# Column norms as two fp32r products of head and tail instead of one fp32 product

## What was changed

The summed squares are split into a head (fp32r, by ScalarE) and a tail (the rest, by VectorE for batch 0 and GpSimd for batch 1). `column_norms` is two fp32r products, of the head and of the tail, that add up in the same PSUM bank. The matrix of ones becomes fp32r. On ScalarE `upper(0, 0)` stands ahead of `half_norms(0)`, and on TensorE `column_norms(0)` stands behind the gram products of rows 0 to 2 of the last tile instead of ahead of them.

```diff
--- before.py
+++ after.py
@@ -51,6 +51,8 @@
         gram2 = sb("gram2", [P, B, NT, N])
         rank = sb("rank", [P, B, NT, N])
         squares = sb("squares", [P, B, CT, N])
+        sum_head = sb("sum_head", [P, B, N], FP32R)
+        sum_tail = sb("sum_tail", [P, B, N], FP32R)
         norms = sb("norms", [P, B, N])
         top = sb("top", [P, B * NT, KNN])
         left = sb("left", [P, B * NT, N], BF16)
@@ -66,7 +68,7 @@
         t_tail = sb("t_tail", [P, B, NT, D], FP32R)
         ident = sb("ident", [P, P])
         ident_bf = sb("ident_bf", [P, P], BF16)
-        ones = sb("ones", [P, P])
+        ones = sb("ones", [P, P], FP32R)
         taken_bf = sb("taken_bf", [P, P], BF16)
         margin = sb("margin", [P, 1])
         zeros = sb("zeros", [P, N], BF16)
@@ -100,6 +102,8 @@
         squares_ready = [sem(f"squares_ready{b}") for b in range(B)]
         pairs_ready = [sem(f"pairs_ready{b}") for b in range(B)]
         square_sums_ready = [sem(f"square_sums_ready{b}") for b in range(B)]
+        sum_head_ready = [sem(f"sum_head_ready{b}") for b in range(B)]
+        sum_tail_ready = [sem(f"sum_tail_ready{b}") for b in range(B)]
         norms_done = [sem(f"norms_done{b}") for b in range(B)]
         norms_copied = [sem(f"norms_copied{b}") for b in range(B)]
         ve_rank_ready = [sem(f"ve_rank_ready{b}") for b in range(B)]
@@ -138,7 +142,7 @@
 
         @block.gpsimd
         def _(pool):
-            pool.memset(ones[:, :], 1.0).then_inc(consts_ready, 1)
+            pool.memset(ones[:, :].bitcast(FP32), 1.0).then_inc(consts_ready, 1)
             pool.memset(margin[:, :], -MARGIN).then_inc(consts_ready, 1)
             for m in (ident, ident_bf, taken_bf):
                 pool.memset(m[:, :], 0.0).then_inc(const_step, 1)
@@ -158,6 +162,11 @@
                     pool.tensor_tensor(rank[:, b, r, :], rank[:, b, r, :], norms[:, b, :],
                                        ALU.subtract).then_inc(pool_rank_ready[b], 1)
 
+            def sum_tails(b):
+                pool.wait_ge(sum_head_ready[b], 1)
+                pool.tensor_tensor(sum_tail[:, b, :], squares[:, b, 0, :], sum_head[:, b, :].bitcast(FP32),
+                                   ALU.subtract).then_inc(sum_tail_ready[b], 1)
+
             def wt_tails(k):
                 pool.wait_ge(wt_head_ready, k + 1)
                 pool.tensor_tensor(wt_tail[:, k, :, :], wt[:, k, :, :], wt_head[:, k, :, :].bitcast(FP32),
@@ -176,6 +185,7 @@
             add_squares(2, 3, pairs_ready[1])
             pool.wait_ge(pairs_ready[1], 2)
             add_squares(0, 2, square_sums_ready[1])
+            sum_tails(1)
             wt_tails(0)
             first_tails(0)
             first_tails(1)
@@ -203,6 +213,10 @@
                 for r in POOL_ROWS[b]:
                     se.wait_ge(mirror_done[b], r)
                     se.activation(rank[:, b, r, :], gram[b][r][:, :], ACT.Copy).then_inc(row_copied[b], 1)
+
+            def sum_heads(b):
+                se.wait_ge(square_sums_ready[b], 1)
+                se.activation(sum_head[:, b, :], squares[:, b, 0, :], ACT.Copy).then_inc(sum_head_ready[b], 1)
 
             def half_norms(b):
                 se.wait_ge(norms_done[b], 1)
@@ -248,8 +262,9 @@
             square(0, 2)
             square(0, 3)
             xyz_heads(1, range(CT))
+            sum_heads(0)
+            upper(0, 0)
             half_norms(0)
-            upper(0, 0)
             square(1, 0)
             upper(0, 1)
             square(1, 1)
@@ -260,6 +275,7 @@
             first_act_heads(0)
             se.wait_ge(consts_ready, 5)
             mix_copy(0, 0)
+            sum_heads(1)
             first_act(0)
             first_act_heads(1)
             mix_copy(0, 1)
@@ -297,6 +313,11 @@
                 ve.tensor_tensor(squares[:, 0, c, :], squares[:, 0, c, :], squares[:, 0, d, :],
                                  ALU.add).then_inc(out_ready, 1)
 
+            def sum_tails(b):
+                ve.wait_ge(sum_head_ready[b], 1)
+                ve.tensor_tensor(sum_tail[:, b, :], squares[:, b, 0, :], sum_head[:, b, :].bitcast(FP32),
+                                 ALU.subtract).then_inc(sum_tail_ready[b], 1)
+
             def leaky(b, t):
                 ve.scalar_tensor_tensor(act[:, b, t, :], feat[:, b, t, :], SLOPE, feat[:, b, t, :],
                                         ALU.mult, ALU.max).then_inc(act_ready[b], 1)
@@ -358,7 +379,9 @@
             add_squares(2, 3, pairs_ready[0])
             ve.wait_ge(pairs_ready[0], 2)
             add_squares(0, 2, square_sums_ready[0])
-            xyz_tails(1, range(CT))
+            xyz_tails(1, [0, 1])
+            sum_tails(0)
+            xyz_tails(1, [2, 3])
             for r in range(NT):
                 choose(0, r)
             choose(1, 0)
@@ -404,8 +427,10 @@
                 tr.then_inc(mirror_done[b], 1)
 
             def column_norms(b):
-                pe.wait_ge(square_sums_ready[b], 1)
-                pe.matmul(norms_ps[b][:, :], ones[:, :], squares[:, b, 0, :], start=True,
+                pe.wait_ge(sum_head_ready[b], 1)
+                pe.matmul(norms_ps[b][:, :], ones[:, :], sum_head[:, b, :], start=True, stop=False)
+                pe.wait_ge(sum_tail_ready[b], 1)
+                pe.matmul(norms_ps[b][:, :], ones[:, :], sum_tail[:, b, :], start=False,
                           stop=True).then_inc(norms_done[b], 1)
 
             def mix_tile(b, r):
@@ -473,8 +498,8 @@
             gram_tiles(0, 1)
             gram_tiles(0, 2)
             pe.wait_ge(consts_ready, 5)
+            gram_tiles(0, 3, [0, 1, 2])
             column_norms(0)
-            gram_tiles(0, 3, [0, 1, 2])
             mirror(0, 1)
             gram_tiles(0, 3, [3])
             gram_tiles(1, 0, [0])
```

## The program it belongs to

```python
def _knn_indices(xyz, k):
    sq = jnp.sum(xyz * xyz, axis=1)
    d2 = sq[:, :, None] + sq[:, None, :] - 2.0 * jnp.einsum('bdn,bdm->bnm', xyz, xyz)
    _, idx = jax.lax.top_k(-d2, k)
    return idx

idx = _knn_indices(xyz, K)                       # K = 8
idx_t = jnp.transpose(idx, (0, 2, 1))[:, None, :, :]
for i in range(NUM_BLOCKS):                      # 4
    shortcut = points
    p = _lrelu(points)                           # slope 0.01
    g = _group_point(p, idx_t)
    c = jnp.einsum('oi,bin->bon', w_center[i], p)
    gn = jnp.einsum('oi,bikn->bokn', w_neighbor[i], g)
    points = (c + gn.sum(axis=2)) / (K + 1.0) + shortcut
return points

# xyz = ctx_4096 (2, 512, 512), points = x (2, 256, 512), w_center = w_neighbor = fside (2, 256, 256)
```

## The kernel as it stood

| what | value |
|---|---|
| time, median of 3 runs (lowest to highest) | 85.94 us (85.11 to 86.57) |
| profiled execution: its own time, its span | 85.73 us, 83.8 us |
| PE busy | 78.1 us (93%), 487 instructions |
| DVE busy | 60.1 us (72%) |
| ACT busy | 40.8 us (49%) |
| POOL busy | 15.6 us (19%) |
| chain that ended last | PE 87%, ACT 9%, DVE 1%, issue 1% |

### Profiler output for the unedited kernel

One profiled execution on the slowest core, in us unless ns is written; L12 is line 12 of the kernel. 1 busy time (PEld: TensorE's weight loads), 2 busy tenths in 40 slices (PEclk: granted clock), 3 DMA queues, 4 the chain that ended last, 5 costly groups with the idle time before them and its releaser, 6 DMA issues.

```text
span 83.8 us, 1247 instructions
## 1 busy us (share of the span) xinstructions
PE 78.1 (93%) x487; PEld 67.9 (81%) x487; DVE 60.1 (72%) x99; ACT 40.8 (49%) x73; POOL 15.6 (19%) x23
## 2 busy tenths in 40 slices
PE   4999997999959999979999999999999999999980
PEld 1399976999749999747899988899988899988880
DVE  1057898999239799926999479999279999463450
ACT  6359959939976629523337403338223337240000
POOL 6100002995992970000000000000000000000000
PEclk9999999999999999999999999999999999999999
DMA  1999980000000000000000000000000000001433
GB/s 34 316 336 368 387 300 10 0 8 0 0 0 0 0 0 4 0 8 0 0 4 0 0 0 0 0 8 0 0 0 0 0 0 0 0 0 57 180 147 125
DMA packets 2950, 4.80 MB, mean 57 GB/s; under 512 B 256, under 2 KB 1024, under 8 KB 2944
## 3 DMA queue, kind: packets, MB, share of 16 engines
q1 hardware_dynamic: 2944, 4.72, 16.0%
HBM read 3.67 MB, written 1.05 MB: 56 GB/s over the span
## 4 chain that ended last, share of the span: by engine, by line
PE 87%; ACT 9%; DVE 1%; issue 1%; ACTq 0%
PE bank L454 36%; PE bank L427 28%; PE bank L387 14%; PE bank L465 4%; ACT act L224 2%; ACT mix L213 2%; PE bank L402 2%; PE bank L418 2%; ACT gram L198 2%; ACT act_head L229 1%; PE bank L408 1%; ACT squares L193 1%; ACT norms L209 1%; PE bank L421 0%; DVE feat L349 0%
## 5 line engine op out<-in xcount | busy, mean ns | idle before, releaser
L454 PE MATMUL bank<-mix,t_tail 128*128 128x512 f32 (+2 forms) x68 | 17.9, 385 | 0.8 <-ACT mix L213 0.8
L454 PE MATMUL bank<-mix,t_head 128*128 128x512 f32 (+2 forms) x68 | 17.5, 380 | 0.0
L427 PE MATMUL bank<-wt_tail,act_head 128*128 128x256 f32 x64 | 16.5, 285 | 0.0
L427 PE MATMUL bank<-wt_head,act_head 128*128 128x256 f32 x64 | 16.4, 283 | 0.0
L241 ACT ACTIVATE act_head<-feat 128x512 fp32r<-128x512 f32 x12 | 7.6, 632 | 16.8 <-DVE feat L337 16.8
L454 PEld LDWEIGHTS bank<-mix,t_tail 128*128 128x128 f32 x68 | 12.1, 188 | 3.0 <-ACT mix L213 1.0
L454 PEld LDWEIGHTS bank<-mix,t_head 128*128 128x128 f32 x68 | 12.5, 188 | 2.4
L330 DVE TENSOR_TENSOR t_tail<-bank,t_head 128x512 fp32r<-128x512 f32 x16 | 11.0, 690 | 4.8 <-ACT t_head L234 4.6
L234 ACT ACTIVATE t_head<-bank 128x512 fp32r<-128x512 f32 x16 | 9.4, 596 | 7.7 <-PE bank L427 6.8
L427 PEld LDWEIGHTS bank<-wt_tail,act_head 128*128 128x128 f32 x64 | 12.2, 191 | 0.2
L427 PEld LDWEIGHTS bank<-wt_head,act_head 128*128 128x128 f32 x64 | 12.2, 191 | 0.1
(11 more groups left out here) (44 smaller groups left out, 89.1 us busy)
## 6 DMA issues: line engine op xcount, KB each, us to landing
xyz<-ctx_dram SPq DMA_DIRECT2D x8, 256.0 KB, 4.7
feat<-x_dram SPq DMA_DIRECT2D x2, 512.0 KB, 7.7
out_dram<-feat SPq DMA_DIRECT2D x3, 256.0 KB, 2.0
wt<-wt_dram SPq DMA_DIRECT2D x1, 512.0 KB, 6.5
out_dram<-feat SPq DMA_DIRECT2D x1, 192.0 KB, 1.9
out_dram<-feat SPq DMA_DIRECT2D x1, 64.0 KB, 1.6
```

The lines of the kernel that those rows point to most:

```text
L427: mm = pe.matmul(t_ps[b][m % H][:, j * D:(j + 1) * D], left_part[:, b, t, m * P:(m + 1) * P], right_part[:, layer, t, :], start=(start and ...
L454: mm = pe.matmul(ps[:, cols], part[:, b, m, t * P:(t + 1) * P], mix[:, b, m, cols], start=(part is t_tail and m == 0), stop=(part is t_hea ...
```

## Timing with the edit

New time over old: 1.0115, so slower.

The changed kernel took 86.60 us (median of 4 runs, 86.42 to 86.77) beside 86.06 us before (4 runs, 85.11 to 86.57). The ratio is 1.0115 with a 95% interval of 1.0064 to 1.0166, which is 0.55 to 1.43 us of 86.06. It is slower, by less than 2%. Every ratio here is worked out from the fast executions alone, so it need not equal the quotient of the two medians (here 1.0063). The profiled execution took 86.77 us, with a span of 84.9 us against 83.8.

The account below looks back on a forecast made before the run. TensorE was taken to bound nearly the whole span (93% busy), standing still twice for ScalarE on the chain of waits. Batch 0's and batch 1's delays both last: 85.94 + 0.54 + 0.52 = 87.0 us, range 86.2 to 88.0.

Parts of the forecast that it names:

- The freed TensorE time: Norm products on TensorE: two fp32r products free about 0.44 us per batch, but no wait for ScalarE ends sooner by that.
- Batch 0, forecast +0.54 us: First mirror: norms end near 12.74 us, then ScalarE's halving, square and second upper copy; mirror near 14.2 instead of 13.66.
- Batch 1, forecast +0.52 us: ScalarE's gapless stretch from 19.04 us to the mirror at 24.61: the second head adds one pass, +0.52 us.
- GpSimd in time: Batch 1: GpSimd's 1.3 us tail delays the second norm product, but TensorE has nearly 1 us slack; later tails arrive in time.
- The way to the other side: Whole kernel: ScalarE's delays fall into its idle time and TensorE's savings of 0.88 us stay, about 85.1 us.

## Looking back

### Why the prediction was right

The forecast was 87.0 us, a loss of 1.06 us on 85.94, within 2%. The runs gave 86.60 us and a ratio of 1.0115, which is a loss of 0.99 us (0.55 to 1.43), and a second set 1.0114.

**Main cause.** The loss comes from ScalarE, for which TensorE waits twice. A mirror is the transpose with which TensorE fills the lower half of the gram matrix from ScalarE's copy of the upper. The first mirror of batch 0 starts 0.56 us later (3.54 instead of 2.98 us after TensorE has done the third tile's products), and a ScalarE pass of 0.52 us more stands before the mirror of batch 1 (11.50 instead of 10.95 us between the mirrors). Together the mirror of batch 1 moves back by 1.11 us, and the span grew by 1.1 us. The work behind it takes 59.2 us in every trace. The two parts are told apart by traces only. The times do not tell them apart: the whole change took 1.0115 of before, the change of batch 0 alone 1.0108 and that of batch 1 alone 1.0039 (0.9998 to 1.0079).

**The freed TensorE time does not reach the end by itself.** The step was that TensorE waits for ScalarE at both places, so a shorter product saves nothing there. TensorE's waits ahead of the two mirrors grew from 0.48 to 1.48 us and from 0.96 to 1.38. With the split in batch 1 alone the mirror came 0.53 us later, though its product was cheaper. The fp32 product held the chain for 0.91 us, an fp32r product for 0.23 to 0.25. (The Trainium skill, "FP8 and Floating Point Precision", section "TensorE Precision Notes", gives four passes for true fp32. The trace agrees in time: 0.91 / 0.235 is 3.9, with 0.235 us for one of the fp32r mixing products.)

**Batch 0, forecast +0.54 us.** The step was that the norms, now behind nine gram products, end near 12.74 us and that the halving, a square and the second upper copy follow one another on ScalarE until 14.2 us. The trace has 12.69 and 14.16. The order is what costs: with the order alone and the old fp32 product the mirror was 0.94 us later, of which the two cheaper products give back 0.38. With the halving moved behind the second upper copy and the head of batch 1 moved early the wait was gone and the kernel took 85.55 us, 0.9969 of before (0.9922 to 1.0017). The two fp32r products in the old place, ahead of the nine gram products, were not run. VectorE's tail was ready at 11.88 us in the changed kernel's trace, 1.26 us after the third tile's products, so TensorE would have waited for it there for about a microsecond (an estimate from this trace).

What the forecast missed is that VectorE's tail can end last. With batch 0 alone changed the kernel took 1.0108 of before (1.0067 to 1.0149), about 0.9 us, not 0.5. In its trace the tail was ready only at 12.15 us, and the second product waited for it, 0.57 us behind the first instead of 0.23. In the traces, then, batch 0 costs 0.56 us or about 1.0, by how late VectorE's sum of the squares ends against TensorE's products. Which of the two is usual is not shown. In the two traces of the changed kernel it was the smaller one, so that the forecast of the whole came out this close (1.06 against 0.99 us) is in part luck.

**Batch 1, forecast +0.52 us.** The step was that the second head, one more ScalarE pass, falls into a stretch in which ScalarE never idles. The trace has it there, 0.52 us. With the head moved ahead of the mixing copy, into idle time, the distance between the mirrors fell from 11.50 to 10.90 us with the same work on all engines. The time of that kernel, 1.0102 of before (1.0034 to 1.0170), neither confirms nor denies it; in its profiled execution TensorE came to the end of the third tile 0.76 us later than in the changed kernel's.

**GpSimd in time.** The step was that GpSimd's tail of batch 1 (1.3 us) and all that it pushes back come early enough. The tail made TensorE wait 0.2 us in batch 1, before a mirror for which TensorE waited 1.4 us anyway, and the work behind that mirror took no longer. The tail took 1.28 us on GpSimd and 0.69 on VectorE. (The Trainium skill, "GPSIMD Engine Reference", section "Engine selection", says about twice as slow with two inputs; the trace agrees, 1.9 times.)

**The way to the other side** was that ScalarE's delays fall into its idle time while the saving of TensorE stays (85.1 us). They did not, in this order of its list. With the early head and the late halving they mostly did, and the kernel came to 85.55 us beside 85.73 before. That is no measurable gain: the first mirror came 0.91 us earlier than before, but 0.37 of it was lost again because the early head and the mixing copy waited for GpSimd's additions. The late halving alone was not tried in the kernel before, so it is not shown that the cheaper products had a share in it.

### What to carry to other kernels

Before an operation of the busiest engine is made cheaper, look at what that engine's next wait ends on. Where that is a helper engine, the price of the change is what it adds to or delays on the helper's list, and the saved time only makes the wait longer. And an in-order list makes work wait that needs nothing: here the mirror needed no norms, but its upper copy stood behind their halving.

### What the runs showed that was not expected

The early products ran at little more than half rate in some executions, though the windows of the profile give a granted clock of 1.00 for the same time. Timeline of TensorE in the kernel with the head of batch 1 moved ahead of the mixing copy:

```profile
6.24 0.52 PE L410 MATMUL bank<-xyz_tail,xyz_head 128*128 128x384 f32 x1
6.56 0.52 PE L410 MATMUL bank<-xyz_head,xyz_tail 128*128 128x384 f32 x1
```

The same view of the changed kernel, the same two instructions:

```profile
5.82 0.34 PE L410 MATMUL bank<-xyz_tail,xyz_head 128*128 128x384 f32 x1
6.00 0.34 PE L410 MATMUL bank<-xyz_head,xyz_tail 128*128 128x384 f32 x1
```

They start 0.32 us apart in one and 0.18 in the other. That moves the end of the third tile's products by up to a microsecond and is as large as the effect under study. The cause is open.

In the profiled execution with batch 0 alone changed the granted clock fell from 2.4 to 1.2 GHz after TensorE's idle time of 1.48 us. Windows of TensorE: stretch, length, busy (instructions), granted clock, DMA share, GB/s.

```profile
13.00:14.00 1.00, 0.00 (x0) 1.00 0.01 4
14.00:15.00 1.00, 0.82 (x5) 0.85 0.00 0
15.00:16.00 1.00, 1.00 (x4) 0.50 0.00 0
...
18.00:19.00 1.00, 1.00 (x9) 0.94 0.00 0
```

From one mirror to the other it then took 26.70 - 14.18 = 12.52 us instead of 10.95. The same idle time of 1.48 us left the clock at 1.00 in the two traces of the changed kernel and in those of two kernels more (the head of batch 1 moved early; the new order with the old fp32 products), so this is a risk of the longer wait and not its rule. One further execution of the changed kernel took 89.04 us at a mean granted clock of 0.98, beside 86.38 to 87.21 for the others of its set; without a trace, where its clock fell is not known.
